# Routing stage of a mixture-of-experts kernel: half-column w1 tiles behind the gather, xs in three pieces, w1 in four, a new split of the evictions, idle products

## The chip, the cores and the metric

One Trainium2 chip (trn2), one of its cores. The metric is the device time of one execution in microseconds (us); several executions of the kernel before were timed, and one execution was profiled. PE is TensorE, DVE VectorE, ACT ScalarE, POOL GpSimd, SP SyncE; PEld is the weight load of a matmul.

## What is computed

A gated cross-attention block, then a mixture of eight experts with capacity routing, on 16 batches of 128 tokens and 256 dimensions, in fp32.

```python
x = x + jnp.tanh(g_xattn[0]) * _L0_xattn_ref(_layernorm(x), ctx, ctx, Wq, bq, Wk, bk, Wv, bv, Wo, bo)   # 16 heads of 16
x = x + jnp.tanh(g_ffn[0]) * _L0_ffn_ref(_layernorm(x), router_w, w1, b1, w2, b2)
...
capacity = max(1, int(Sz * CAP_FACTOR / E) + 1)          # 33 of 128 tokens per expert and batch
scores = softmax(einsum('bsd,ed->bse', x, router_w))
gate_vals, sel_idx = top_k(swapaxes(scores, 1, 2), capacity)
tokens = x[b_idx, sel_idx]                               # 8 experts x 33 tokens of each batch
h = gelu(einsum('becd,edh->bech', tokens, w1) + b1)      # 256 -> 1024
y = einsum('bech,ehd->becd', h, w2) + b2                 # 1024 -> 256
out = zeros_like(x).at[b_idx, sel_idx].add(y * gate_vals[..., None])
```

## The kernel before, in words

Each engine has its own program, written out by hand in program order; semaphores are the only order between engines. Products in fp32 accuracy are made of three passes: both operands are split into a high part (rounded to fp32r, a copy on ACT) and a low part (the rest, a subtraction on POOL or DVE), and `product` (L1285 to L1292) issues high by high (L1288), high by low (L1290) and low by high (L1292).

The program has four parts: the projections, the attention of the 16 batches, the **routing**, and the experts with the scatter behind them. The change lies in the routing, between the last attention batches and the first products of expert 0:

1. *Scores.* PE makes the last router logits (`router_products`, L1454, bank 7). DVE takes the row maximum (L1176), subtracts it (L1177), computes the last four tokens' 1/std and shift from ACT's root (`ln2_inverse`, L1145 and L1146; the root is L778), multiplies (L1180); ACT takes the exponential (L827); DVE makes the softmax (L1182 to L1184). PE transposes the scores (L1530).
2. *Selection.* DVE takes the 33 highest of each row in five rounds (L1192, L1195), marks and ranks them (L1196 to L1199). PE transposes the ranks (L1532). DVE compares them with the slot numbers, two batches at a time: `hot_rows` writes the one-hot matrix `onehot` in eight steps (L1205).
3. *Tokens.* Meanwhile ACT normalizes each batch (`norm_tokens`, L788) and rounds it (`high_tokens`, L792, `tok_hi`); POOL makes `tok_lo` (L588). Each of four buffers `x2n` is used again after POOL is done with it. ACT also rounds all of expert 0's w1 in one instruction (`high_w1(0)`, L818, after token batch 10), and POOL makes its low part in one instruction behind all 16 `tok_lo` (`split_w1(0)`, L595).
4. *Gather.* PE multiplies, batch by batch, the tokens with the one-hot matrix: four matmuls of 264 columns per batch (L1542), into one of three pairs of PSUM banks, 2 and 3, 4 and 5, or 6 and 7. A batch waits for its one-hot columns, its `tok_lo` and for the eviction of the batch three before it (`selected`). The evictions to `xsel` (`batch_out`) are shared out by the table `DVE_OUT`: batches 9, 11, 13 and 15 on DVE (L1219), the other twelve on ACT (L831).
5. *xs of expert 0.* The gathered columns are split again: ACT makes `xs_hi` (L845) and DVE `xs_lo` (L1223), in two pieces: batches 0 to 11 (`EARLY`) and 12 to 15.
6. *Expert 0.* PE waits for both xs pieces and all of `w1_lo`, then makes eight tiles `m` of the hidden layer, each in two column halves `n` of 264 columns (half 0 is batches 0 to 7, half 1 is batches 8 to 15), in banks 0 and 1 or 2 and 3; ACT applies the GELU (L862), after a table load (L855); DVE splits h (L1248, L1249). The transposes of the one-hot matrix (L1557, L1558) and the second layer follow.

Experts 1 to 7 go through the same `stage_f` with whole xs and whole w1. SP loads the next expert's w1 as soon as `w1_lo` of the present one is done (L492), and its w2 likewise (L494). Behind `w1_lo` POOL has `gate_parts` (L600 to L603) and `hot_b` (L607).

The wait that starts expert 0 on PE, and the rule of the banks in the gather:

```python
pe.wait_ge(xslo_ready, e + 2)
pe.wait_ge(w1lo_ready, e + 1)
...
ins = pe.matmul(ps[:, 2 * (b % 3 + 1) + k, 0:SLOTS], part[:, b, k * P:k * P + P], onehot[:, b, :], ...)
```

## Time and profile before

| | |
|---|---|
| median of 3 timed runs | 418.3 us (417.02 to 419.3) |
| profiled execution | 418.0 us, span 416.3 us, so 1.7 us lie outside the span |
| PE, PEld busy | 373.0 us (90%), 360.5 us (87%) |
| DVE, ACT, POOL busy | 296.6 us (71%), 266.9 us (64%), 176.2 us (42%) |
| chain that ended last | PE 71%, DVE 14%, ACT 5%, issue 5%, DMA 2% |
| DMA | 48.95 MB, mean 118 GB/s |

The span is cut into 40 slices of 10.4 us, one digit each (busy share in tenths, 9 is 90% or more). Apart from the start and the end, PE has less than that in two places, around 52 to 83 us and around 156 to 198 us, and in both the mean granted TensorE clock is lower too. The second place is the routing:

```
PE   2889976899999998277999999999999999999895
PEclk9999996899999999759999999999999999999998
```

A granted clock of 1.00 is the 2.4 GHz level, 0.50 the 1.2 GHz level; a value between is a stretch in which it changed. In the rows, a line number is that of the kernel before, `idle before <-releaser` in brackets is the time for which the engine had nothing to do ahead of this instruction and what ended it. A matmul's duration holds its way through the array; the spacing of the starts is what it costs in a sequence.

### The profile page before, as it was taken

What the parts mean: (1) busy time and instruction counts of PE and PEld (TensorE: products, weight loads), DVE (VectorE), ACT (ScalarE), POOL (GpSimd) and SP (SyncE); (2) the same over time, 40 slices, a digit from 0 to 9 for tenths busy, and PEclk for the clock granted to TensorE, in tenths of its full rate; (3) what the DMA queues carried; (4) which work ended last, traced back from release to release, by engine and by line L of the source; (5) the groups of instructions that cost most, each with busy time, mean ns of one, the idle gap of its engine ahead of it and who ended that gap; (6) DMA issues with size and microseconds to landing.
All of it is one profiled execution on the core that took longest, in us unless ns stands there. A gap on an engine that the chain in (4) does not pass through costs nothing.

```text
span 416.3 us, 11122 instructions
## 1 busy us (share of the span) xinstructions
PE 373.0 (90%) x3787; PEld 360.5 (87%) x3787; DVE 296.6 (71%) x677; ACT 266.9 (64%) x493; POOL 176.2 (42%) x158
## 2 busy tenths in 40 slices
PE   2889976899999998277999999999999999999895
PEld 2789976888988887277999999999999999999795
DVE  6699977889888988665927558292855739283684
ACT  4389976888888888996625446353545535351695
POOL 3156676877777786566040310404040130400154
PEclk9999996899999999759999999999999999999998
DMA  7558999557758560002041322404132230300022
GB/s 224 172 161 220 259 256 267 148 156 207 194 166 204 153 240 27 28 0 102 2 126 79 101 101 60 142 0 144 57 101 101 89 113 0 100 1 0 22 93 90
DMA packets 39626, 48.95 MB, mean 118 GB/s; under 512 B 3534, under 2 KB 33452, under 8 KB 39596
## 3 DMA queue, kind: packets, MB, share of 16 engines
q1 hardware_dynamic: 37964, 46.99, 37.8%
q10 hardware_dynamic: 1632, 1.57, 1.3%
q8 instruction: 17, 0.28, 0.3%
q14 instruction: 13, 0.11, 0.1%
HBM read 34.79 MB, written 8.39 MB: 104 GB/s over the span
## 4 chain that ended last, share of the span: by engine, by line
PE 71%; DVE 14%; ACT 5%; issue 5%; DMA 2%; DVEq 0%; ACTq 0%; SPq 0%; POOL 0%; POOLq 0%
PE ps L1288 18%; PE ps L1292 18%; PE ps L1290 18%; DVE mneg L991 6%; PE ps L1353 3%; PE ps L1542 3%; PE ps L1605 2%; PE ps L1620 2%; PE ps L1391 1%; PE ps L1392 1%; ACT yrow_hi L898 1%; DMA cin<-in_ctx_dram 1%; PE ps L1454 1%; DMA wraw<-in_L_xattn_Wk_dram 1%; PE ps L1557 1%
## 5 line engine op out<-in xcount | busy, mean ns | idle before, releaser
L595 POOL TENSOR_TENSOR w_lo<-w1raw,w_hi 128x2048 fp32r<-128x2048 f32 x8 | 36.8, 4602 | 131.0 <-ACT w_hi L818 131.0
L576 POOL TENSOR_TENSOR p_lo<-p,p_hi 128x512 f16<-128x512 f32 x64 | 74.5, 1169 | 22.6 <-ACT p_hi L749 22.2
L862 ACT ACTIVATE h<-ps,const_t 128x528 f32<-128x528 f32 x64 | 44.7, 700 | 40.7 <-PE ps L1292 40.7
L1260 DVE TENSOR_SCALAR xsel<-ps,const_t 128x528 f32 (+1 forms) x16 | 12.3, 769 | 59.6 <-PE ps L1292 59.6
L1288 PE MATMUL ps<-xs_hi,w_hi 128*128 128x264 f32 x256 | 51.8, 283 | 3.0 <-DVE xs_lo L1223 2.7
L1288 PE MATMUL ps<-h_hi,w_hi 128*128 128x264 f32 x256 | 52.8, 288 | 0.0
L1290 PE MATMUL ps<-h_lo,w_hi 128*128 128x264 f32 x256 | 52.1, 285 | 0.0
L1292 PE MATMUL ps<-h_hi,w_lo 128*128 128x264 f32 x256 | 52.1, 285 | 0.0
L1290 PE MATMUL ps<-xs_lo,w_hi 128*128 128x264 f32 x256 | 51.9, 284 | 0.0
L1292 PE MATMUL ps<-xs_hi,w_lo 128*128 128x264 f32 x256 | 51.8, 283 | 0.0
L991 DVE TENSOR_REDUCE mneg<-ps 128x4 f32<-128x512 f32 x64 | 43.4, 684 | 5.3 <-PE ps L1353 4.6
L1249 DVE TENSOR_TENSOR h_lo<-h,h_hi 128x528 fp32r<-128x528 f32 x64 | 45.4, 709 | 2.2
L823 ACT ACTIVATE w_hi<-w2raw 128x2048 fp32r<-128x2048 f32 x8 | 15.4, 1920 | 47.2 <-PE ps L1292 47.2
L741 ACT ACTIVATE p<-ps 128x512 f32<-128x512 f32 x64 | 37.8, 590 | 7.5 <-PE ps L1392 7.5
L1288 PEld LDWEIGHTS ps<-xs_hi,w_hi 128*128 128x128 f32 x256 | 39.4, 188 | 3.4 <-DVE xs_lo L1223 2.9
L749 ACT ACTIVATE p_hi<-p 128x512 f16<-128x512 f32 x64 | 40.2, 629 | 1.1
L1288 PEld LDWEIGHTS ps<-h_hi,w_hi 128*128 128x128 f32 x256 | 39.7, 189 | 0.0
L1292 PEld LDWEIGHTS ps<-xs_hi,w_lo 128*128 128x128 f32 x256 | 39.7, 189 | 0.0
L1290 PEld LDWEIGHTS ps<-h_lo,w_hi 128*128 128x128 f32 x256 | 39.7, 188 | 0.0
L1292 PEld LDWEIGHTS ps<-h_hi,w_lo 128*128 128x128 f32 x256 | 39.6, 188 | 0.0
L1290 PEld LDWEIGHTS ps<-xs_lo,w_hi 128*128 128x128 f32 x256 | 39.4, 188 | 0.0
L1248 DVE CAST h_hi<-h 128x528 fp32r<-128x528 f32 x64 | 27.7, 433 | 15.2 <-ACT h L862 14.4
(195 smaller groups left out, 1041.5 us busy)
## 6 DMA issues: line engine op xcount, KB each, us to landing
w1raw<-in_L_ffn_w_dram SPq DMA_DIRECT2D x8, 1024.0 KB, 4.9
w2raw<-in_L_ffn_w_dram SPq DMA_DIRECT2D x8, 1024.0 KB, 5.5
...
```

The lines of the kernel that those rows point to most:

```text
L576: pool.tensor_tensor(p_lo[r][:, heads, :], p32[:, g], p_hi[r][:, heads, :], ALU.subtract).then_inc(plo_ready, 1)
L595: pool.tensor_tensor(w1_lo[:], w1raw[:], f32(w1_hi[:]), ALU.subtract).then_inc(w1lo_ready, 1)
L741: act.activation(p32[:, g].rearrange("p h t -> p (h t)"), ps[:, g % 2, :], ACT.Exp, scale=float(DK) ** -0.5).then_inc(exp_done, 1)
L749: act.activation(p_hi[r][:, GH * g:GH * g + GH, :], p32[:, g], ACT.Copy).then_inc(phi_ready, 1)
L823: act.activation(w2_hi[:], w2raw[:], ACT.Copy).then_inc(w2hi_ready, 1)
L862: act.activation(h32[m % 2][:], ps[:, 2 * (m % 2):2 * (m % 2) + 2, 0:HALF], ACT.Gelu, bias=b1_col(e, m)).then_inc(gelu_done, 1)
L991: dve.tensor_reduce(mneg[u % 2][:, GH * g:GH * g + GH], ps[:, 5 + g % 2, :].rearrange("p (h t) -> p h t", h=GH), AX, ALU.max, negate=True) ...
L1248: step.then_wait(dve.tensor_copy(h_hi[:, m], h32[m % 2][:]))
L1249: dve.tensor_tensor(h_lo[:, m], h32[m % 2][:], f32(h_hi[:, m]), ALU.subtract).then_inc(hlo_ready, 1)
L1288: pe.matmul(outs[j], hi, rhs_hi[j], start=first, stop=False)
L1290: pe.matmul(outs[j], hi, rhs_lo[j], start=False, stop=False)
L1292: ins = pe.matmul(outs[j], lo, rhs_hi[j], start=False, stop=last)
```

## The change

- *Idle products.* `idle_products(count, bank, columns)` issues matmuls of the bf16 identity with 512 columns of the constant `head_row` into bank 3, which nothing reads: 4 behind the last router products, 10 behind the transpose of the scores, 2 behind the transpose of the ranks.
- *`ln2_inverse`* of the last four batches stands ahead of the wait for the logits instead of behind L1177.
- *w1 of expert 0* is split in four pieces of 256 columns. ACT rounds pieces 0 and 1 (`first_w1`) in the end of the attention, ahead of `norm_tokens(0)`, and pieces 2 and 3 behind token batch 9's rounding; POOL makes the low parts of pieces 0 and 1 ahead of all `tok_lo`, of 2 and 3 behind them. One piece of token work (`norm_tokens(4)`, `high_tokens(3)`) goes behind the score chain on ACT.
- *Evictions.* Batches 5, 7, 9, 11, 12 and 15 are DVE's, the other ten ACT's; on ACT they stand between the last three batches' token work. The gather begins with banks 6 and 7 (`gather_bank`), so that batch 15 ends there.
- *xs of expert 0* is made in three pieces: batches 0 to 7, 8 to 12 and 13 to 15. On DVE the first piece stands ahead of the last batch's eviction.
- *Expert 0's first products.* `hidden(m, ns)` makes tile m for the column halves `ns`. Behind the gather PE makes half 0 of tiles 0 and 1, on piece 0 of xs and of w1; then it waits for all of xs and makes half 1 of these two tiles, then tiles 2 to 7 whole, each pair of tiles on its own w1 piece.
- For the other experts the semaphore `w1lo_ready` counts by four, with one instruction as before.

```diff
-EARLY = 12
+XS_PIECES = [(0, 8), (8, 13), (13, 16)]
-DVE_OUT = (9, 11, 13, 15)
+DVE_OUT = (5, 7, 9, 11, 12, 15)
+W1_PIECES = 4
+    def gather_bank(b):
+        return 2 * ((b + 2) % 3 + 1)
...
         # SyncE, stage_f
-            need(sp, w1lo_ready, e)
+            need(sp, w1lo_ready, W1_PIECES * e)
...
         # GpSimd
+        def first_w1(n):
+            pool.wait_ge(w1hi_ready, n + 1)
+            pool.tensor_tensor(w1_piece(w1_lo, n), w1_piece(w1raw, n), f32(w1_piece(w1_hi, n)), ALU.subtract).then_inc(w1lo_ready, 1)
+        first_w1(0)
+        first_w1(1)
         low_tokens(0, NB)
-        split_w1(0)
+        first_w1(2)
+        first_w1(3)
...
         # ScalarE
         high_o(end, 2)
+        first_w1(0)
+        x2t_out(end, 1, C_BANKS[1], 0)
+        first_w1(1)
         norm_tokens(0)
-        x2t_out(end, 1, C_BANKS[1], 0)
+        high_o(end, 3)
...
-        norm_tokens(4)
-        high_tokens(3)
         x2t_out(end, 3, C_BANKS[3], 0)
         ln2_root(FIRST, NB)
...
-        for b in range(5, NB):
+        for b in range(4, 13):
             norm_tokens(b)
             high_tokens(b - 1)
             if b == 10:
-                high_w1(0)
-            if b >= NB - 3:
-                batch_out(b - (NB - 3))
-        high_tokens(NB - 1)
+                first_w1(2)
+                first_w1(3)
+        high_tokens(12)
...
+        batch_out(0)
+        norm_tokens(13)
+        batch_out(1)
+        high_tokens(13)
...
+        batch_out(10)
+        first_xs(0)
+        batch_out(13)
+        batch_out(14)
+        first_xs(1)
+        first_xs(2)
         act.activation(table_of[:, 2:3], eps[:], ACT.Gelu)
...
         # VectorE
+        ln2_inverse(FIRST, NB, 2)
         dve.wait_ge(logit_done, NB)
...
-        ln2_inverse(FIRST, NB, 2)
         dve.wait_ge(ln2_ready, NB)
...
-        for b in DVE_OUT:
+        for b in DVE_OUT[:-1]:
             batch_out(b)
-        low_xs(0, slice(0, EARLY))
-        low_xs(0, slice(EARLY, NB))
+        first_xs(0)
+        batch_out(DVE_OUT[-1])
+        first_xs(1)
+        first_xs(2)
...
         # TensorE
+        def idle_products(count, bank, columns):
+            for n in range(count):
+                pe.matmul(ps[:, bank, 0:columns], ident_b[:], head_row[:, 0:columns // P, :], start=True, stop=True)
...
         router_products(end, 3)
+        idle_products(4, 3, 4 * P)
         pe.wait_ge(score_ready, 1)
         pe.transpose(ps[:, 0, 0:P], score[:].rearrange("p b e -> p (b e)"), ident[:]).then_inc(score_tr, 1)
+        idle_products(10, 3, 4 * P)
         pe.wait_ge(rank_ready, 1)
         pe.transpose(ps[:, 1, 0:P], rank[:], ident[:]).then_inc(rank_tr, 1)
+        idle_products(2, 3, 4 * P)
...
         def stage_f(e):
-            pe.wait_ge(xslo_ready, e + 2)
-            pe.wait_ge(w1lo_ready, e + 1)
+            first = is_known(e) and e == 0
+            if first:
+                pe.wait_ge(w1lo_ready, 1)
+                pe.wait_ge(xslo_ready, 1)
+                hidden(0, [0])
+                selected(pe, 14)
+                hidden(1, [0])
+            pe.wait_ge(xslo_ready, e + len(XS_PIECES))
+            if not first:
+                pe.wait_ge(w1lo_ready, W1_PIECES * (e + 1))
             for m in range(MH):
+                if first and m % (MH // W1_PIECES) == 0:
+                    pe.wait_ge(w1lo_ready, m * W1_PIECES // MH + 1)
                 need(pe, gelu_done, MH * e + m - 1)
-                outs = [ps[:, 2 * (m % 2) + n, 0:HALF] for n in range(2)]
...
+                hidden(m, [1] if first and m < 2 else [0, 1]).then_inc(h_done, 1)
```

PE's program between the last router products (`const_t,x2t`) and the gather (`onehot`), before:

```order
L1454 MATMUL ps<-const_t,x2t_182 128x8 x2
L1530 MATMUL ps<-ident,score 128x128
L1532 MATMUL ps<-ident,rank 128x128
L1542 MATMUL ps<-onehot,tok_hi 128x264
L1542 MATMUL ps<-onehot,tok_lo 128x264
```

and now:

```order
L1498 MATMUL ps<-const_t,x2t_182 128x8 x2
L1375 MATMUL ps<-head_row,ident_b 128x512 x4
L1575 MATMUL ps<-ident,score 128x128
L1375 MATMUL ps<-head_row,ident_b 128x512 x10
L1578 MATMUL ps<-ident,rank 128x128
L1375 MATMUL ps<-head_row,ident_b 128x512 x2
L1589 MATMUL ps<-onehot,tok_hi 128x264
```

The two transposes stay where they were; 16 products of 512 columns stand between them.

ACT's program from the last token batches (`x2n` is `norm_tokens`, `tok_hi` is `high_tokens`) over the evictions (`xsel<-ps`) to `xs_hi`, before:

```order
L788 ACTIVATE x2n_122<-x2r_180,shift_of,rstd_75 128x256 [waits x2_ready,tlo_ready,ln2_ready]
L792 ACTIVATE tok_hi<-x2n_121 128x256 [waits x2n_act]
L831 ACTIVATE xsel<-ps 128x2x264 [waits gather_done]
L792 ACTIVATE tok_hi<-x2n_122 128x256 [waits x2n_act]
L831 ACTIVATE xsel<-ps 128x2x264 [waits gather_done] x8
L845 ACTIVATE xs_hi<-xsel 128x2x396 [waits sel_dve,sel_act]
L831 ACTIVATE xsel<-ps 128x2x264 [waits gather_done]
L845 ACTIVATE xs_hi<-xsel 128x2x132 [waits sel_dve,sel_act]
L855 ACT_TABLE_LOAD
```

and now:

```order
L852 ACTIVATE xsel<-ps 128x2x264 [waits gather_done] x2
L805 ACTIVATE x2n_121<-x2r_179,shift_of,rstd_75 128x256 [waits x2_ready,tlo_ready,ln2_ready]
L852 ACTIVATE xsel<-ps 128x2x264 [waits gather_done]
L809 ACTIVATE tok_hi<-x2n_121 128x256 [waits x2n_act]
L852 ACTIVATE xsel<-ps 128x2x264 [waits gather_done]
L805 ACTIVATE x2n_122<-x2r_180,shift_of,rstd_75 128x256 [waits x2_ready,tlo_ready,ln2_ready]
L852 ACTIVATE xsel<-ps 128x2x264 [waits gather_done]
L809 ACTIVATE tok_hi<-x2n_122 128x256 [waits x2n_act]
L852 ACTIVATE xsel<-ps 128x2x264 [waits gather_done]
L864 ACTIVATE xs_hi<-xsel 128x2x264 [waits sel_dve,sel_act]
L852 ACTIVATE xsel<-ps 128x2x264 [waits gather_done] x2
L864 ACTIVATE xs_hi<-xsel 128x2x165 [waits sel_dve,sel_act]
```

The token work of the last batches now stands behind evictions that wait for the gather, and the first `xs_hi` stands ahead of the last two evictions of ACT.

PE's program at the end of the gather and the start of expert 0's products, before:

```order
L1542 MATMUL ps<-onehot_118,tok_hi_128 128x264
L1542 MATMUL ps<-onehot_118,tok_lo_130 128x264
L1288 MATMUL ps<-xs_hi_132,w1_hi_124 128x264 [waits w1lo_ready,xslo_ready]
L1288 MATMUL ps<-xs_hi_132,w1_hi_124 128x264
L1290 MATMUL ps<-xs_lo_133,w1_hi_124 128x264 x2
```

and now (rows that repeat are left out between the three waits):

```order
L1589 MATMUL ps<-onehot_118,tok_lo_130 128x264
L1327 MATMUL ps<-xs_hi_132,w1_hi_124 128x264 [waits xslo_ready,w1lo_ready]
L1329 MATMUL ps<-xs_lo_133,w1_hi_124 128x264
...
L1327 MATMUL ps<-xs_hi_132,w1_hi_124 128x264 [waits sel_dve,sel_act]
...
L1327 MATMUL ps<-xs_hi_132,w1_hi_124 128x264 [waits w1lo_ready,xslo_ready]
```

One wait for everything has become three: for the first pieces, for the eviction of batch 13 (whose banks tile 1 takes), and, 12 products later, for the rest of xs.

## Rows read from the trace of the kernel before

**Rows 1.** Stretches: us, busy of PE, PEld, DVE, ACT, POOL, granted clock, DMA.

```profile
191.00:193.40 2.40, 0.00 (x0) 0.00 (x0) 2.39 (x3) 1.95 (x4) 2.32 (x4) 1.00 0.64 239
206.00:416.30 210.30, 204.16 (x1726) 202.65 (x1724) 127.39 (x247) 102.66 (x158) 47.26 (x29) 0.99 0.23 75
```

**Rows 2.** Chain that ended last, 169 to 194 us: start, us, what.

```profile
180.06 10.69 PE ps L1542 x64
190.77 0.71 DVE xsel L1219
191.48 1.92 DVE xs_lo L1223 x2
```

**Rows 3.** Timeline of PE: start, duration, instruction, idle before and its releaser.

```profile
168.76 0.44 PE L1446 MATMUL ps<-ident,x2r 128*128 128x128 f32 x2 [0.23 <-DVE x2r L1085]
...
173.07 0.48 PE L1530 MATMUL ps<-ident,score 128*128 128x128 f32 x1 [2.79 <-DVE score L1184]
178.69 0.48 PE L1532 MATMUL ps<-ident,rank 128*128 128x128 f32 x1 [5.14 <-DVE rank L1199]
...
180.42 0.42 PE L1542 MATMUL ps<-onehot,tok_lo 128*128 128x264 f32 x1
180.64 0.42 PE L1542 MATMUL ps<-onehot,tok_hi 128*128 128x264 f32 x1
...
190.33 0.28 PE L1542 MATMUL ps<-onehot,tok_hi 128*128 128x264 f32 x1
190.45 0.28 PE L1542 MATMUL ps<-onehot,tok_lo 128*128 128x264 f32 x1
193.45 0.51 PE L1288 MATMUL ps<-xs_hi,w_hi 128*128 128x264 f32 x2 [2.71 <-DVE xs_lo L1223]
```

**Rows 4.** Half-microsecond stretches in which the granted clock changes (columns of rows 1).

```profile
65.50:66.00 0.50, 0.00 (x0) 0.00 (x0) 0.50 (x1) 0.50 (x2) 0.50 (x2) 0.96 1.23 335
76.00:76.50 0.50, 0.50 (x17) 0.50 (x16) 0.36 (x2) 0.50 (x1) 0.50 (x1) 0.80 0.00 0
171.50:172.00 0.50, 0.00 (x0) 0.00 (x0) 0.24 (x1) 0.22 (x2) 0.00 (x0) 0.78 0.00 0
185.00:185.50 0.50, 0.50 (x4) 0.50 (x4) 0.00 (x0) 0.50 (x2) 0.50 (x1) 0.57 0.00 0
```

**Rows 5.** Timeline of PE around the other fall of the clock.

```profile
67.66 0.37 PE L1381 MATMUL ps<-ident,mneg 128*16 128x128 f32 x1 [3.07 <-DVE mneg L991]
```

**Rows 6.** Timeline of DVE in the routing, and one xs_lo of a later expert.

```profile
170.32 0.29 DVE L1176 TENSOR_REDUCE lmax<-ps 128x16 f32<-128x128 f32 x1 [0.94 <-PE ps L1454]
...
170.97 0.18 DVE L1145 RECIPROCAL rstd<-std 128x4 f32<-128x4 f32 x1
...
171.45 0.29 DVE L1180 TENSOR_TENSOR logits<-logits,rstd 128x128 f32<-128x128 f32 x1
...
179.21 5.01 DVE L1205 TENSOR_TENSOR onehot<-ps,slot_no 128x528 fp32r<-128x528 f32 x8 [0.57 <-PE ps L1532]
...
191.40 1.23 DVE L1223 TENSOR_TENSOR xs_lo<-xsel,xs_hi 128x792 fp32r<-128x792 f32 x1
...
208.91 1.25 DVE L1223 TENSOR_TENSOR xs_lo<-xsel,xs_hi 128x1056 fp32r<-128x1056 f32 x1
```

**Rows 7.** Timeline of ACT in the routing.

```profile
169.51 0.29 ACT L778 ACTIVATE std<-mean_var,eps 128x4 f32<-128x4 f32 x1
...
176.78 1.90 ACT L818 ACTIVATE w_hi<-w1raw 128x2048 fp32r<-128x2048 f32 x1
...
184.71 3.15 ACT L831 ACTIVATE xsel<-ps 128x528 f32<-128x528 f32 x6
```

**Rows 8.** Timeline of POOL behind the tokens.

```profile
185.58 4.61 POOL L595 TENSOR_TENSOR w_lo<-w1raw,w_hi 128x2048 fp32r<-128x2048 f32 x1
...
191.73 2.15 POOL L607 CAST hot_b<-onehot 128x528 bf16<-128x528 f32 x2
...
216.02 0.62 POOL L607 CAST hot_b<-onehot  x1
```

More of the change, by code:

```diff
@@ L792, in high_tokens, with first_w1 @@
             act.activation(tok_hi[:, b, :], x2n[b % 4][:], ACT.Copy).then_inc(thi_ready, 1)
+        def first_w1(n):
+            act.wait_ge(w1_landed, 16)
+            act.activation(w1_piece(w1_hi, n), w1_piece(w1raw, n), ACT.Copy).then_inc(w1hi_ready, 1)
         end = NB // 4 - 1
@@ L817, in high_w1 @@
             need(act, h_done, MH * e)
-            act.activation(w1_hi[:], w1raw[:], ACT.Copy).then_inc(w1hi_ready, 1)
+            act.activation(w1_hi[:], w1raw[:], ACT.Copy).then_inc(w1hi_ready, W1_PIECES)
         def high_w2(e):
@@ L845, in high_xs, with first_xs @@
             act.activation(per_batch(xs_hi[:])[:, :, batches], of_expert(xsel, e)[:, :, batches], ACT.Copy).then_inc(xshi_ready, 1)
-        for b in range(3, NB):
-            if b not in DVE_OUT:
-                batch_out(b)
-            if b == EARLY:
-                selected(act, EARLY)
-                high_xs(0, slice(0, EARLY))
-        selected(act, NB)
-        high_xs(0, slice(EARLY, NB))
+        def first_xs(n):
+            selected(act, XS_PIECES[n][1])
+            high_xs(0, slice(*XS_PIECES[n]))
+        batch_out(0)
+        norm_tokens(13)
+        batch_out(1)
+        high_tokens(13)
+        batch_out(2)
+        batch_out(3)
+        norm_tokens(14)
+        batch_out(4)
+        high_tokens(14)
+        batch_out(6)
+        norm_tokens(15)
+        batch_out(8)
+        high_tokens(15)
+        batch_out(10)
[4 more added lines that the diff above has]
+        first_xs(2)
         act.activation(table_of[:, 2:3], eps[:], ACT.Gelu)
@@ L1218, in batch_out, with low_xs, first_xs @@
             dve.wait_ge(gather_done, b + 1)
-            dve.tensor_copy(xsel[:, :, b, :], ps[:, 2 * (b % 3 + 1):2 * (b % 3 + 2), 0:SLOTS]).then_inc(sel_dve, 1)
-        def low_xs(e, batches=slice(0, NB)):
-            dve.wait_ge(xshi_ready, 1 if batches.start == 0 and batches.stop < NB else e + 2)
+            dve.tensor_copy(xsel[:, :, b, :], ps[:, gather_bank(b):gather_bank(b) + 2, 0:SLOTS]).then_inc(sel_dve, 1)
+        def low_xs(e, batches=slice(0, NB), piece=len(XS_PIECES) - 1):
+            dve.wait_ge(xshi_ready, e + piece + 1)
             dve.tensor_tensor(per_batch(xs_lo[:])[:, :, batches], of_expert(xsel, e)[:, :, batches],
                               per_batch(f32(xs_hi[:]))[:, :, batches], ALU.subtract).then_inc(xslo_ready, 1)
-        for b in DVE_OUT:
+        def first_xs(n):
+            low_xs(0, slice(*XS_PIECES[n]), n)
+        for b in DVE_OUT[:-1]:
             batch_out(b)
-        low_xs(0, slice(0, EARLY))
-        low_xs(0, slice(EARLY, NB))
+        first_xs(0)
+        batch_out(DVE_OUT[-1])
+        first_xs(1)
+        first_xs(2)
         def cut_gates(i, c):
@@ L1541, in _ @@
                 for part in (tok_hi, tok_lo):
-                    ins = pe.matmul(ps[:, 2 * (b % 3 + 1) + k, 0:SLOTS], part[:, b, k * P:k * P + P], onehot[:, b, :],
+                    ins = pe.matmul(ps[:, gather_bank(b) + k, 0:SLOTS], part[:, b, k * P:k * P + P], onehot[:, b, :],
                                     start=(part is tok_hi), stop=(part is tok_lo))
@@ L1560, in turn_hot, with hidden @@
             ins.then_inc(hot_turned, 1)
-        def stage_f(e):
-            pe.wait_ge(xslo_ready, e + 2)
-            pe.wait_ge(w1lo_ready, e + 1)
+        def hidden(m, ns):
+            outs = [ps[:, 2 * (m % 2) + n, 0:HALF] for n in ns]
+            for k in range(KD):
+                ins = product(outs, w1_hi[:, k, m * P:m * P + P], w1_lo[:, k, m * P:m * P + P],
+                              [xs_hi[:, k, halves[n]] for n in ns], [xs_lo[:, k, halves[n]] for n in ns], k == 0, k == KD - 1)
+            return ins
+        def stage_f(e):
+            first = is_known(e) and e == 0
[8 more added lines that the diff above has]
+                pe.wait_ge(w1lo_ready, W1_PIECES * (e + 1))
             for m in range(MH):
+                if first and m % (MH // W1_PIECES) == 0:
+                    pe.wait_ge(w1lo_ready, m * W1_PIECES // MH + 1)
                 need(pe, gelu_done, MH * e + m - 1)
-                outs = [ps[:, 2 * (m % 2) + n, 0:HALF] for n in range(2)]
-                for k in range(KD):
-                    ins = product(outs, w1_hi[:, k, m * P:m * P + P], w1_lo[:, k, m * P:m * P + P],
-                                  [xs_hi[:, k, s] for s in halves], [xs_lo[:, k, s] for s in halves], k == 0, k == KD - 1)
-                ins.then_inc(h_done, 1)
+                hidden(m, [1] if first and m < 2 else [0, 1]).then_inc(h_done, 1)
             pe.wait_ge(parts_ready, 1)
```

11 lines of the change are left out of this document (6 added, 5 removed).

## The prediction

> **What bounds the kernel now.** I read the stretches first. Behind the routing PE is busy for 204.2 of 210.3 us [rows 1]: the experts are bound by PE, so time that the routing gives up is kept to the end. In the routing PE is not the bound throughout, and I read the chain of waits from 169 to 194 us: the softmax and the 33 highest on DVE, then the gather on PE (10.69 us for 64 matmuls), one eviction and 1.92 us of `xs_lo` on DVE, then expert 0's first product [rows 2]. PE's timeline shows what that means for it: it waits 2.79 us for the scores, 5.14 us for the ranks and, counted from where its last gather matmul has been fed (190.45 + 0.12), 2.88 us for xs [rows 3].
>
> The third view is the granted clock. It fell to 1.2 GHz at about 171.78 (0.78 is the mean of the stretch 171.5 to 172) and came back to 2.4 GHz at about 185.43 [rows 4]. So the first 24 gather matmuls cost 0.22 us each, the last 40 cost 0.12 us, by the spacing of their starts [rows 3]. Before the fall PE had been idle since 170.28; the rise came 5.4 us after the gather began. The other fall, at 65.96, lies in a PE gap of 3.07 us, and there the rise took from 67.66 to 76.2, 8.6 us [rows 4, 5].
>
> **The change part by part**, against the profiled execution's own 418.0 us (the median of the runs shown is 418.3, 0.3 more).
>
> *1. The score chain.* `ln2_inverse` moves ahead of the logits. It takes 171.45 - 170.97 = 0.48 us on DVE; ACT's root is done at 169.80 [rows 7], and DVE is idle for 0.94 us up to 170.32 [rows 6], so it fits just under that idle time. Gain 0.48. If the root came later, up to 0.48 would be lost again. The four idle products end before the scores are there. Their price has no row: by columns, 512 for 264, I estimate 0.24 us at full clock and 0.43 at half, so 1.0 to 1.7 us inside a wait of 2.79. If they hold the clock up to the scores, the transpose takes 0.22 instead of 0.48 [rows 3]. Bounds 0 and 0.26, taken 0.2. The gather starts 0.65 earlier, at 179.4.
>
> *2. The ten and the two idle products.* Ten take 2.4 us at full clock (4.3 at half), up to about 175.2 of a wait that now ends near 178.0. Nothing queued on PE is delayed, and a gap of 2.8 us is left in place of 5.14. Does the clock fall in it? Three PE gaps are nearest: 2.79 us (fell), 3.07 (fell), 2.71 at 190.7 (did not) [rows 3 to 5]; behind the last the clock stayed at 1.00 [rows 1]. Two of three fell, so I take the fall. Then the two products behind the rank transpose run at half clock, 0.9 us, beside the first one-hot step (5.01/8 = 0.63 us and a start-up [rows 6]); they cost 0 to 0.2, taken 0.
>
> *3. The gather.* With the clock at half and rising 5.4 us after its start as before, 24 x 0.22 + 40 x 0.12 is again about 10.2 us, 10.7 with its ends. The evictions must keep up: at half clock a batch takes 0.88 us, at full 0.49; an eviction is 0.52 on ACT (3.15/6) [rows 7] and 0.71 on DVE [rows 2], and ten on ACT and six on DVE are 5.3 and 4.3 us. DVE can evict nothing until the one-hot steps are done, about 183.6; its first batch, 5, is gathered about 184.7 then. On ACT the last token batches stand behind evictions that wait for the gather; at half clock that is slack. Gain 0; the gather ends at about 190.1.
>
> *4. The gap behind the gather*, the main term. The first piece of xs holds batches 0 to 7, evicted long before. Its `xs_hi` has the elements of one eviction, 0.5 us on ACT, under the gather; its `xs_lo` is 0.6 to 0.7 us by 1.25 us for 1056 elements [rows 6], behind batch 12's eviction of 0.71. Batch 12 is gathered 1.5 us ahead of the end, so the piece is there when PE is; I leave 0.1. Then 12 products of 0.12 give PE 1.46 us of its own work. Meanwhile batch 15's eviction (0.71), its `xs_hi` and its `xs_lo` (each 0.25 to 0.4 by the same row) need 1.5 us behind the end of the last matmul, so PE waits 0.1 to 0.2. To that comes what POOL does to DVE: `xs_lo` of 792 elements took 1.23 us beside POOL, where 1056 take 1.25 alone, and two `hot_b` casts took 2.15 where one takes 0.62 [rows 6, 8]. At 0.3 for the two last pieces together, PE waits 0.4. Gain 2.88 - 0.1 - 0.4 = 2.4, between 1.3 (rival 3) and 2.75.
>
> *5. Expert 0.* The GELU's table load stands behind the last `xs_hi`, and tile 2 waits for the first GELU; tiles 0 and 1 now give less cover. 0 to 0.3, taken 0.1 as a loss.
>
> *6. w1 in pieces.* On ACT two pieces (1.90/4 and a start, about 0.53 us each [rows 7]) take the place of a token batch ahead of the scores, two stand where the whole w1 was: 0.2 us more in all, in a stretch with slack. On POOL two of 1.15 us (4.61/4 [rows 8]) go ahead of `tok_lo`, which nobody needs until 179; two follow it. The last is done about when `w1_lo` was before, so SP's load of the next w1 starts no later, and gate_parts and hot_b behind it on POOL are not late either. 0.
>
> **Sum**: 0.65 + 2.4 - 0.1 = 2.95, so 418.0 - 3.0 = **415.0 us**.
>
> **The rivals.**
>
> 1. *The idle products hold the clock.* For it: the gap of 2.71 us that did not fall [rows 1, 3]; against it the two that did. Then the gather would need only 16 x 0.49 = 7.8 us on PE, but now the evictions bind: three bank pairs, each 0.49 for the matmuls, 0.16 until the last is out, 0.5 to 0.7 for the eviction, and at the start ACT is still at its token work. I put the gather at 9.3 us, 1.4 less: 413.7, down to 413.3. The Trainium skill, "TensorE: Matmul & The Clock Gate", section "Why this matters for your kernels", warns of idle gaps between bursts of matmuls as what halves the clock; by it this would be the case if the gap that is left is short enough, and the rows stand on both sides of that.
> 2. *A long half-clock stretch*, as at 67.66: the rise takes 8.6 us, 39 matmuls at half instead of 24, 15 x 0.1 = 1.5 us: 416.5. For it, the rows at 76; against it, that this same gather had its clock back in 5.4.
> 3. *POOL stands in xs_lo's way.* Its last two w1 pieces now fall on the end of the gather; a piece is 1.15 us, and if `xs_lo` waits for a whole one, PE's start is that much later: 416.1. For it, the stretched casts and `xs_lo` [rows 6, 8]; against it, the gather ends late enough that the pieces may be through. The Trainium skill, "SBUF — State Buffer", section "SBUF: two separate sides", says that a VectorE instruction with two SBUF inputs and a GpSimd one exclude each other for the whole instruction. By that rule the loss would be up to this piece; the stretched rows agree with it.
> 4. *Slower: the clock does not rise in the gather.* If waits for evictions break up PE's work, all 64 matmuls may run at half: 64 x 0.22 = 14.1 us, to 193.5, where the first product started before, and the products behind it cost double until the rise. From a rise later than about 14 us behind the gather's start the kernel is slower; at 16 us by about 1.3: 419.3. Against it: at half clock the evictions are quicker than PE.
> 5. *The change does not do what it says*: the first piece is not ready early, because the counts that guard it wait for a late eviction. Then only term 1 and a little of 4 are left: 417.3.
>
> **How the numbers follow.** Forecast 0.50, rivals 0.22, 0.10, 0.10, 0.04, 0.04. The range 413.3 to 416.7 takes in the forecast's own bounds (413.9 to 416.2), most of rival 1, rival 3 and half of rival 2, and leaves out under 0.2. A measurement of this kernel can tell about 0.5%, 2.1 us, from no change: faster is below 416.2. The forecast, rival 1, six tenths of rival 3 and four tenths of rival 2 lie there: 0.82. Slower is rival 4: 0.04. The rest, 0.14, is the same.
>
> **What would show it.** Right: the gather starts near 179.4; granted clock 0.50 in a stretch before it and back by 186; first w1 product within 0.3 us of the last gather matmul; a second wait behind 12 products of under 0.6; batch 12's and 15's evictions on DVE directly behind their matmuls. Wrong: a clock of 1.00 from 165 on (rival 1); a rise after 187 (2, 4); `xs_lo` starting behind its releaser, at the end of a POOL `w1_lo` piece (3); the first product behind the last eviction (5). The forecast is wrong if the time from the last gather matmul to tile 2 is not shorter by 2 us, whatever the sum says.

## The result: 415.4 us, and the profile after

The changed kernel took 415.42 us in the median of 15 runs (413.09 to 416.43), the kernel before 417.84 in 15 runs of the same set; the ratio is 0.9933, 95% interval 0.9913 to 0.9953. The forecast was 415.0. The table sets the two profiled executions side by side (416.13 us with a span of 414.4, against 418.0 and 416.3). Each number is a difference of two rows of the timelines; they are counted from the row maximum of the logits on DVE, since that began at 170.32 before and 169.90 after, and at 170.91 in a second profile of the changed kernel (f1), so the change did not do it. The last two rows lie at the end of the program: the first transpose that turns the experts' outputs back into rows, and the scatter of the third batch behind it.

| us | before | after | difference | forecast |
|---|---|---|---|---|
| row maximum to scores | 2.41 | 1.93 | -0.48 | -0.48 |
| row maximum to gather | 9.74 | 9.56 | -0.18 | -0.65 |
| gather, first to last matmul | 10.39 | 9.90 | -0.49 | 0 |
| last gather matmul to the second layer of expert 0 | 15.88 | 13.55 | -2.33 | -2.3 |
| of that, up to tile 2 | 6.02 | 3.94 | -2.08 | -2.3 |
| second layer to the first transpose of the end | 180.00 | 180.02 | 0 | 0 |
| that transpose to the third scatter | 6.80 | 8.42 | +1.62 | 0 |

Up to the second layer the change gained 3.0 us, as the sum said, but in two of its three places by another amount. PE's timeline of the changed kernel (the bracket is the idle time before, and what ended it):

```profile
172.17 0.48 PE L1575 MATMUL ps<-ident,score 128*128 128x128 f32 x1 [1.43 <-DVE score L1218]
172.44 3.65 PE L1375 MATMUL ps<-head_row,ident_b 128*128 128x512 bf16 x10
178.24 0.33 PE L1578 MATMUL ps<-ident,rank 128*128 128x128 f32 x1 [2.15 <-DVE rank L1233]
178.40 0.93 PE L1375 MATMUL ps<-head_row,ident_b 128*128 128x512 bf16 x2
179.46 0.56 PE L1589 MATMUL ps<-onehot,tok_hi 128*128 128x264 f32 x1
...
181.58 0.42 PE L1589 MATMUL ps<-onehot,tok_lo 128*128 128x264 f32 x1
181.80 0.35 PE L1589 MATMUL ps<-onehot,tok_hi 128*128 128x264 f32 x1
181.99 0.28 PE L1589 MATMUL ps<-onehot,tok_lo 128*128 128x264 f32 x1
...
189.36 0.28 PE L1589 MATMUL ps<-onehot,tok_lo 128*128 128x264 f32 x1
189.62 0.36 PE L1327 MATMUL ps<-xs_hi,w_hi 128*128 128x264 f32 x1
...
191.03 0.28 PE L1331 MATMUL ps<-xs_hi,w_lo 128*128 128x264 f32 x1
191.41 0.39 PE L1327 MATMUL ps<-xs_hi,w_hi 128*128 128x264 f32 x1
...
193.30 0.48 PE L1327 MATMUL ps<-xs_hi,w_hi 128*128 128x264 f32 x2 [0.15 <-ACT h L896]
...
196.43 0.48 PE L1327 MATMUL ps<-xs_hi,w_hi 128*128 128x264 f32 x2
...
202.91 0.48 PE L1327 MATMUL ps<-h_hi,w_hi 128*128 128x264 f32 x2
```

L1375 are the idle products. Against [rows 3] the reader is to see four things: the scores' transpose still takes 0.48; the gather starts at 179.46, and its matmuls are 0.22 apart up to 181.58 and 0.12 from 181.99 on; the first product follows the last gather matmul by 0.26, of which 0.12 is that matmul, where it was 3.00; and behind the twelve half-column products PE waits again from 191.15 to 191.41 and, for the GELU, from about 192.98 to 193.30, where tile 2 begins. Tile 2, and behind it tile 4, which begins at 196.43 above, in the kernel before:

```profile
196.47 0.41 PE L1288 MATMUL ps<-xs_hi,w_hi 128*128 128x264 f32 x2
...
199.82 0.51 PE L1288 MATMUL ps<-xs_hi,w_hi 128*128 128x264 f32 x2 [0.28 <-ACT h L862]
```

The granted clock in stretches (columns: the stretch, its length, busy us and instructions of PE, PEld, DVE, ACT and POOL, then the granted clock, DMA share, GB/s):

```profile
171.50:172.00 0.50, 0.00 (x0) 0.00 (x0) 0.43 (x3) 0.50 (x3) 0.00 (x0) 0.70 0.00 0
175.00:175.50 0.50, 0.50 (x4) 0.26 (x3) 0.43 (x3) 0.50 (x2) 0.43 (x2) 0.89 0.00 0
178.50:179.00 0.50, 0.50 (x3) 0.00 (x1) 0.40 (x1) 0.50 (x2) 0.32 (x1) 0.53 0.00 0
181.50:182.00 0.50, 0.50 (x5) 0.50 (x4) 0.50 (x2) 0.50 (x2) 0.00 (x0) 0.56 0.00 0
386.50:387.00 0.50, 0.50 (x5) 0.47 (x6) 0.50 (x3) 0.32 (x1) 0.00 (x0) 0.74 0.00 0
387.00:390.00 3.00, 3.00 (x16) 2.90 (x15) 2.12 (x6) 1.83 (x5) 0.43 (x1) 0.50 0.00 0
390.00:390.50 0.50, 0.50 (x5) 0.50 (x5) 0.00 (x0) 0.50 (x2) 0.29 (x1) 0.85 0.00 0
```

A value between 0.50 and 1.00 marks a change of level. The clock fell near 171.70, as in [rows 4], rose among the ten idle products, fell again at 178.5, and rose at 181.9, which is 2.5 us behind the gather's start and not 5.4. It fell once more from 386.7 to 390.2, in the end stage, where it had stayed at 1.00 before: that is the +1.62. DVE and then POOL, same columns as PE's timeline:

```profile
169.70 0.16 DVE L1180 SCALAR_TENSOR_TENSOR shift_of<-mean_var,rstd 128x4 f32<-128x4 f32 x1
169.90 0.29 DVE L1211 TENSOR_REDUCE lmax<-ps 128x16 f32<-128x128 f32 x1
...
177.00 0.86 DVE L1232 TENSOR_TENSOR_SCAN rank<-ones,chosen 128x128 f32<-128x128 f32 x1
...
188.73 0.74 DVE L1257 TENSOR_TENSOR xs_lo<-xsel,xs_hi 128x528 fp32r<-128x528 f32 x1
...
190.30 1.05 DVE L1257 TENSOR_TENSOR xs_lo<-xsel,xs_hi 128x330 fp32r<-128x330 f32 x2
...
172.06 5.51 POOL L598 TENSOR_TENSOR tok_lo<-x2n,tok_hi 128x256 fp32r<-128x256 f32 x7 [2.44 <-ACT tok_hi L809]
...
187.62 3.01 POOL L602 TENSOR_TENSOR w_lo<-w1raw,w_hi 128x512 fp32r<-128x512 f32 x2
```

The shift of `ln2_inverse` (169.70) is now done ahead of the row maximum. The scan that makes the ranks takes 0.86, where it took 0.42 at 177.89 before. It lies beside the seventh of the `tok_lo` that POOL made from 172.06 to 177.57; before there were six, and POOL was through ahead of the scan, at 177.68.

### The profile page after: what moved, and what is told of

It reads as the page before. It is cut to its first block, busy times and chain, and to the rows that moved or that the text cites. A ratio compares the mean times of both kernels' runs of the same rounds, so it can differ in the third digit from the quotient of the medians.

```text
span 414.4 us, 11171 instructions
## 1 busy us (share of the span) xinstructions
PE 380.0 (92%) x3802; PEld 362.7 (88%) x3803; DVE 298.4 (72%) x680; ACT 267.3 (65%) x495; POOL 176.8 (43%) x161
## 4 chain that ended last, share of the span: by engine, by line
PE 69%; DVE 14%; ACT 7%; issue 5%; DMA 2%; POOL 1%; DVEq 1%; SPq 0%; ACTq 0%; POOLq 0%
PE ps L1327 18%; PE ps L1331 17%; PE ps L1329 17%; DVE mneg L1025 5%; PE ps L1397 3%; PE ps L1666 2%; PE ps L1681 2%; PE ps L1589 2%; PE ps L1435 1%; PE ps L1436 1%; ACT yrow_hi L932 1%; DMA wraw<-in_L_xattn_Wk_dram 1%; ACT x2n L805 1%; PE ps L1498 1%; PE ps L1604 1%
## 5 line engine op out<-in xcount | busy, mean ns | idle before, releaser
L611 POOL TENSOR_TENSOR w_lo<-w1raw,w_hi 128x2048 fp32r<-128x2048 f32 x7 | 32.2, 4603 | 127.9 <-ACT w_hi L839 127.9
```

Source lines behind the costliest of these rows:

```text
L611: pool.tensor_tensor(w1_lo[:], w1raw[:], f32(w1_hi[:]), ALU.subtract).then_inc(w1lo_ready, W1_PIECES)
```

## Experiments

All ratios are to the kernel before, timed beside each kernel; the profile numbers are worked out as in the table above. "Second layer" is counted from the row maximum.

| kernel | ratio, 95% interval | scan | gather starts | gather | last gather matmul to second layer | second layer |
|---|---|---|---|---|---|---|
| before | | 0.42 | 9.74 | 10.39 | 15.88 | 36.01 |
| changed | 0.9933 (0.9913 to 0.9953) | 0.86 | 9.56 | 9.90 | 13.55 | 33.01 |
| changed again (f1) | 0.9914 (0.9884 to 0.9945) | 0.87 | 9.71 | 9.89 | 13.54 | 33.14 |
| whole tiles (e3) | 0.9977 (0.9944 to 1.0011) | 0.86 | 9.55 | 9.63 | 15.19 | 34.37 |
| w1 whole (e4) | 1.0019 (0.9990 to 1.0048) | 0.87 | 9.56 | 10.05 | 17.96 | 37.57 |
| evictions as before (f3) | 0.9966 (0.9945 to 0.9988) | 0.87 | 9.56 | 10.54 | 14.67 | 34.77 |
| no idle products (e1) | 0.9924 (0.9899 to 0.9948) | 0.87 | 9.71 | 10.41 | 13.62 | 33.74 |
| before plus idle products (e2) | 0.9985 (0.9958 to 1.0012) | 0.42 | 9.62 | 10.06 | 16.72 | 36.40 |
| twenty idle products (e5) | 0.9910 (0.9878 to 0.9943) | 0.87 | 9.57 | 9.41 | 13.53 | 32.51 |
| w1 pieces earlier (e6) | 0.9881 (0.9853 to 0.9910) | 0.42 | 9.26 | 9.91 | 13.50 | 32.67 |
| ln2_inverse back (e7) | one run | 0.87 | 10.05 | 9.92 | 13.55 | 33.52 |
| e5 and e6 together (e8) | 0.9879 (0.9852 to 0.9907) | 0.43 | 10.83 | 9.44 | 13.52 | 33.79 |
| tokens first (f2) | 0.9931 (0.9902 to 0.9960) | 0.42 | 9.26 | 10.06 | 13.98 | 33.30 |
| f2, idle in the end (f4) | 0.9911 (0.9880 to 0.9943) | 0.42 | 9.27 | 10.04 | 14.01 | 33.32 |

An interval is some 0.5% or 2 us wide. By time e4 is clear of the changed kernel, e3 and f3 overlap its interval, and e6 and e8 lie just below its first one and overlap that of f1; smaller steps are read from the profiles, and a profile is one execution. In the two of the changed kernel the second layer starts at 33.01 and 33.14. They differ in the clock, though: it fell at 171.70 in one, 1.80 behind the row maximum, and at 168.73 in f1, 2.18 ahead of it and ahead of the idle products. So a step of a tenth or two between two kernels here may be no more than that.

**The half tiles undone (e3).**

```diff
-                pe.wait_ge(xslo_ready, 1)
-                hidden(0, [0])
                 selected(pe, 14)
-                hidden(1, [0])
...
-                hidden(m, [1] if first and m < 2 else [0, 1]).then_inc(h_done, 1)
+                hidden(m, [0, 1]).then_inc(h_done, 1)
```

> The changed kernel with tiles 0 and 1 of expert 0 made whole behind all of xs, as before the change; evictions, the three pieces of xs, the four of w1 and the idle products stay. Theory: the gap from the last gather matmul to the first product grows from 0.26 to about 2.0 us (xs_lo's last piece ends near 191.4), 12 products of 0.12 us fall out of it, the wait of tile 2 for the GELU (0.3) goes: the second layer starts 1.1 to 1.5 us later and the kernel is 1.1 to 1.5 us slower than the changed one. Rival: the table load of the GELU sets tile 2's start, and the half tiles are worth only the 0.3 us or less.

The first product started 2.30 us behind the last gather matmul, and the second layer 1.23 to 1.36 later than in the changed kernel, inside the theory's 1.1 to 1.5; the table load is no rival. The theory's sum had no place for the gather, which took 9.63 here, 0.27 less; behind it the half tiles are worth 1.64 (15.19 against 13.55). PE's timeline of this kernel:

```profile
189.11 0.28 PE L1589 MATMUL ps<-onehot,tok_lo 128*128 128x264 f32 x1
191.41 0.48 PE L1327 MATMUL ps<-xs_hi,w_hi 128*128 128x264 f32 x2 [2.02 <-DVE xs_lo L1257]
```

**w1 of expert 0 in one piece (e4).**

```diff
 # GpSimd
-        first_w1(0)
-        first_w1(1)
         low_tokens(0, NB)
...
-        first_w1(2)
-        first_w1(3)
+        split_w1(0)
 # ScalarE, ahead of the scores
-        first_w1(0)
-        first_w1(1)
 # ScalarE, behind norm_tokens(10) and high_tokens(9)
-                first_w1(2)
-                first_w1(3)
+                high_w1(0)
```

> The changed kernel with expert 0's w1 in one piece at its old places (ACT behind token batch 10, POOL behind all tok_lo); half tiles, evictions, xs pieces and idle products stay. Theory: w1_lo starts behind the last tok_lo, near 187.6, and takes 4.6 to 5.2 us, so the first product waits for it until 192.2 to 192.8 in place of 189.6; the second wait (0.26) and tile 2's wait (0.3) go; the second layer starts 2.0 to 2.7 us later, which takes back nearly all of the change's gain. Rival: w1_lo is worth nothing in pieces, since POOL has it done when xs is there: within 0.3 us of the changed kernel.

It cost 4.4 to 4.6 us, twice what the theory said, and took back the whole gain (ratio 1.0019). DVE's, POOL's and PE's timeline:

```profile
188.87 3.99 DVE L1251 TENSOR_TENSOR xs_lo<-xsel,xs_hi 128x528 fp32r<-128x528 f32 x1
...
187.75 4.54 POOL L609 TENSOR_TENSOR w_lo<-w1raw,w_hi 128x2048 fp32r<-128x2048 f32 x1
...
189.49 0.28 PE L1583 MATMUL ps<-onehot,tok_lo 128*128 128x264 f32 x1
193.01 0.56 PE L1321 MATMUL ps<-xs_hi,w_hi 128*128 128x264 f32 x1 [3.23 <-DVE xs_lo L1251]
```

And the clock of this kernel behind that start, in stretches as above:

```profile
193.00:196.00 3.00, 2.99 (x13) 3.00 (x14) 1.25 (x3) 1.86 (x3) 2.54 (x6) 0.50 0.77 257
196.00:196.50 0.50, 0.50 (x4) 0.50 (x4) 0.00 (x0) 0.00 (x0) 0.00 (x0) 0.62 1.11 459
```

PE's first product waited for `xs_lo` last, as its bracket says, and `w1_lo` had come shortly before. The first piece of `xs_lo`, 0.74 in the changed kernel, took 3.99: it ended at 192.86, 0.57 behind the end of POOL's `w_lo` at 192.29. So it stood behind POOL's instruction for all that was left of that one's time. That is the mechanism of rival 3 of the prediction, but it adds only those 0.57 us: `w1_lo` alone would have held PE up to 192.29, as the theory said. The larger part of what the theory lacked is the clock. Behind PE's wait of 3.23 us the products ran at half clock up to about 196.4, some 3.4 us, in which PE did what takes 1.7 at full clock.

**The evictions shared as before (f3).**

```diff
-DVE_OUT = (5, 7, 9, 11, 12, 15)
+DVE_OUT = (9, 11, 13, 15)
...
+        batch_out(5)      # ScalarE, behind batch_out(4)
+        batch_out(7)      # behind batch_out(6)
-        batch_out(13)
+        batch_out(12)
```

> The changed kernel with the sharing of the evictions from before: 9, 11, 13 and 15 on DVE, the other twelve on ACT, in the order of the batches and between the token batches as now. Theory: ACT sets the pace of the gather's second half, and two more evictions of 0.52 us on it lengthen the gather by 0.6 to 1.3 us, to 10.5 to 11.2, and the second layer's start with it. Rival: the gather is held by PE and DVE, ACT has the slack, and the gather stays within 0.2 us of 9.90: the new sharing is then worth nothing.

The gather took 10.54, the lower end of the theory's range. And the kernel lost another 1.1 behind it, which neither theory expected. DVE's and POOL's timeline:

```profile
190.43 1.69 DVE L1259 TENSOR_TENSOR xs_lo<-xsel,xs_hi 128x528 fp32r<-128x528 f32 x1
...
189.04 2.51 POOL L602 TENSOR_TENSOR w_lo<-w1raw,w_hi 128x512 fp32r<-128x512 f32 x2
```

POOL's two w1 pieces of about 1.26 each end near 190.3 and at 191.55; `xs_lo` was due at 190.43 and ended at 192.12, 0.57 behind the second piece, the same 0.57 as in e4. Here the first product's own piece of `w1_lo` was long done, so this is the mechanism of rival 3 by itself: `xs_lo` lost 0.95 (1.69 less 0.74), where that rival put up to 1.15.

**Without idle products (e1), and idle products alone (e2).** e1 is the changed kernel less these three calls; e2 is the kernel before with them, at the same places.

```diff
-        idle_products(4, 3, 4 * P)
...
-        idle_products(10, 3, 4 * P)
...
-        idle_products(2, 3, 4 * P)
```

> The changed kernel without its 16 idle products; all else stays. Theory: what they brought is an earlier rise of the clock in the gather (2.5 us after its start instead of 5.4), so without them the rise comes 4 to 6 us into the gather, some 20 to 26 matmuls cost 0.22 us instead of 11, and the gather, 9.90 us from its first to its last matmul, takes 10.3 to 10.7; the second layer of expert 0 starts 0.4 to 0.8 us later, at 203.5 to 203.9 on the changed kernel's clock of events, and the kernel is 0.3 to 0.8 us slower than the changed one. First rival: evictions set the pace of the gather whatever the clock is, and the gather stays within 0.15 us of 9.90. Second rival: the forecast's own, that idle products are worth nothing, 0 both in the clock and in the gather.

> The kernel before plus the 16 idle products alone. Theory: the clock rises nearer to the gather's start (2 to 3 us behind it instead of 5.4), and the gather takes 10.0 to 10.4 us from first to last matmul instead of 10.39 as before; the score transpose still runs at half clock, 0.48 us; the whole gains 0 to 0.4 us and cannot be told from 0 by time. Rival: the clock holds from the scores into the gather (all 64 matmuls at 0.12 us), and since the evictions of this kernel are mostly ACT's, the gather takes 9.2 to 9.6: 0.8 to 1.2 us faster.

In e1 the clock came back 5.2 us behind the gather's start at 178.93 (0.90 in the stretch below), 24 matmuls went at half clock, the gather took 10.41, and the second layer started 0.60 to 0.73 later than in the changed kernel. So the idle products bring about 0.6 us in the profile, which the ratios, 0.9924 without and 0.9933 with them, are too wide to show. The stretch of its clock with the rise:

```profile
184.00:184.50 0.50, 0.50 (x6) 0.50 (x6) 0.06 (x1) 0.50 (x2) 0.00 (x0) 0.90 0.00 0
```

In e2 they shortened the gather by 0.33, too. But then, in PE's timeline of that kernel:

```profile
188.77 0.28 PE L1550 MATMUL ps<-onehot,tok_lo 128*128 128x264 f32 x1
191.32 0.52 PE L1288 MATMUL ps<-xs_hi,w_hi 128*128 128x264 f32 x2 [2.27 <-DVE xs_lo L1223]
```

and in the stretches of its clock:

```profile
192.50:193.00 0.50, 0.50 (x6) 0.50 (x5) 0.00 (x0) 0.00 (x0) 0.00 (x0) 0.82 0.96 393
195.00:195.50 0.50, 0.50 (x4) 0.50 (x4) 0.11 (x1) 0.00 (x0) 0.00 (x0) 0.50 0.00 0
```

PE had been idle for 2.27 us and busy again for 1.5 when the clock fell at about 192.8, and the second layer came 0.39 later than before. Behind the wait of 2.71 of the kernel before it had not fallen [rows 1, 3]. The half tiles of the change close that gap. Whether they save such a fall too is not shown: in e3, with a wait of 2.02 at this place, it did not come.

**Twenty idle products in place of ten (e5).**

```diff
-        idle_products(10, 3, 4 * P)
+        idle_products(20, 3, 4 * P)
```

> The changed kernel with twenty idle products instead of ten behind the transpose of the scores, so that PE has no gap of more than about 0.2 us up to the ranks. Theory: the clock that rose among the idle products does not fall again, all 64 gather matmuls run at the 2.4 GHz level, but the last two thirds of the gather go at the pace of the evictions and of the last token batches on ACT, so that of the 1.1 us that the 11 half-clock matmuls cost only 0.2 to 0.6 comes back: gather 9.3 to 9.7 us in place of 9.90. The idle products end within 0.2 us of the ranks. First rival: PE sets the gather's pace, and it takes 8.8 us or less. Second rival: the clock falls all the same ahead of the gather, and nothing changes (9.9 or more, a granted clock of 0.50 in it).

PE's timeline of e5, and then its stretches:

```profile
172.82 5.52 PE L1375 MATMUL ps<-head_row,ident_b 128*128 128x512 bf16 x20
178.62 0.34 PE L1578 MATMUL ps<-ident,rank 128*128 128x128 f32 x1 [0.28 <-DVE rank L1233]
```

```profile
175.00:179.50 4.50, 4.11 (x19) 1.58 (x17) 3.73 (x14) 4.50 (x12) 3.18 (x5) 1.00 0.00 0
179.50:182.00 2.50, 2.15 (x16) 2.00 (x16) 2.50 (x5) 1.98 (x5) 1.73 (x3) 1.00 0.00 0
```

The products reached up to the ranks, and the clock stayed at 1.00 from 175 to the end of the gather. All 64 matmuls ran at full clock, and the gather took 9.41: 0.5 less, as the theory had it, and not the 1.1 by which the matmuls were shorter.

**POOL out of the scan's way (e6), and ln2_inverse back (e7).** e6 puts ACT's w1 pieces 2 and 3 one token batch earlier; e7 puts the call of `ln2_inverse` behind the subtraction. The two edits:

```diff
-            if b == 10:
+            if b == 9:
                 first_w1(2)
...
-        ln2_inverse(FIRST, NB, 2)
         dve.wait_ge(logit_done, NB)
...
         step.then_wait(dve.tensor_tensor(logits[:], raw_logits, ..., ALU.subtract))
+        ln2_inverse(FIRST, NB, 2)
```

> The changed kernel with ACT's w1 pieces 2 and 3 behind token batch 8 instead of 9, so that POOL has no tok_lo beside the scan that makes the ranks. Theory: DVE's scan took 0.86 instead of 0.42 us because the seventh tok_lo on POOL, which the change moved behind the scores, lay beside it; now the scan takes 0.42 to 0.45, the ranks come 0.4 us earlier, and the gather starts 11.2 us behind the last x2r on DVE instead of 11.66. Rival: the scan is slow for another reason (the idle products on PE, or its own data), and stays at 0.86 with the gather's start at 11.66.

> The changed kernel with ln2_inverse back behind the subtraction of the maximum. Theory: the scores come 0.48 us later, but the scan then begins where POOL's seventh tok_lo ends and takes 0.42 to 0.55 instead of 0.86, so that the ranks come only 0.05 to 0.2 us later than in the changed kernel: what the move of ln2_inverse gained was lost again in the scan. Rival: the scan stays at 0.86 and the ranks come 0.48 us later.

DVE's and POOL's timeline, first of e6, then of e7:

```profile
176.45 0.42 DVE L1232 TENSOR_TENSOR_SCAN rank<-ones,chosen 128x128 f32<-128x128 f32 x1
...
171.51 4.72 POOL L598 TENSOR_TENSOR tok_lo<-x2n,tok_hi 128x256 fp32r<-128x256 f32 x6 [2.45 <-ACT tok_hi L809]
177.35 3.02 POOL L598 TENSOR_TENSOR tok_lo<-x2n,tok_hi 128x256 fp32r<-128x256 f32 x4 [1.11 <-ACT tok_hi L809]
```

```profile
176.93 0.87 DVE L1232 TENSOR_TENSOR_SCAN rank<-ones,chosen 128x128 f32<-128x128 f32 x1
...
172.00 5.52 POOL L598 TENSOR_TENSOR tok_lo<-x2n,tok_hi 128x256 fp32r<-128x256 f32 x7 [3.28 <-ACT tok_hi L809]
```

With POOL idle the scan took 0.42, the gather started 0.30 to 0.45 earlier and the second layer 0.34 to 0.47: shown. For e7 the theory was wrong: the scan stayed at 0.87 and the loss at 0.38 to 0.51. It had left out that on ACT the token batches stand behind the exponential, so that they, and POOL's seventh `tok_lo` (up to 177.52), move later with the scores.

**Both together (e8), and the token batches first (f2, f4).** e8 has the edits of e5 and e6. f2 has that of e6, and the first one below, on ACT; f4 is f2 and the second one, on PE.

```diff
-        batch_out(0)
         norm_tokens(13)
-        batch_out(1)
         high_tokens(13)
-        batch_out(2)
-        batch_out(3)
+        batch_out(0)
         norm_tokens(14)
-        batch_out(4)
+        batch_out(1)
+        batch_out(2)
         high_tokens(14)
-        batch_out(6)
+        batch_out(3)
         norm_tokens(15)
-        batch_out(8)
+        batch_out(4)
         high_tokens(15)
+        batch_out(6)
+        batch_out(8)
...
         turn_rows(1)
+        idle_products(4, 4, 4 * P)
```

> The changed kernel with both: twenty idle products, and ACT's w1 pieces 2 and 3 one token batch earlier. Theory: the two gains stand in sequence (0.4 us at the ranks, 0.2 to 0.6 in the gather), and PE's second layer of expert 0 starts 0.4 to 0.9 us earlier than in the changed kernel, counted from the last x2r (34.2 to 34.7 in place of 35.11); since the idle products now end 0.3 to 0.4 us behind the ranks, up to 0.3 of it may be lost. Rival: the gather is bound by ACT's token batches from its start on, the earlier start is waited off in it, and the second layer starts within 0.15 us of 35.11.

> The changed kernel with ACT's w1 pieces 2 and 3 behind token batch 8, and with ACT's last three token batches ahead of the evictions they stood behind (batch 13 ahead of the eviction of batch 0, where ACT had waited 1.00 us for the gather; 14 and 15 one or two evictions sooner). Theory: ACT sets the gather's pace, so that the 1.0 us that it waited for the gather's first batch comes out of it: the gather takes 9.1 to 9.5 us in place of 9.90, the ranks come 0.3 to 0.4 us earlier, and the second layer of expert 0 starts 0.7 to 1.2 us earlier than in the changed kernel, counted from the row maximum of the logits (33.01). Rival: the gather goes at PE's pace (the half-clock matmuls and the waits for one-hot columns), and takes 9.8 or more; then only the 0.3 of the ranks comes.

> As f2_tokens_first, and with four idle products (bank 4) behind the transposes of scatter batches 0 and 1 in the end stage, in PE's wait of 1.16 us for the first rows. Theory: they fill 0.85 us of that wait and delay nothing; where the clock would have fallen in the end stage, which cost 1.6 us in 3 of 10 profiles so far, it does not, so the time is lower by 0 to 0.5 us in the median, which no timing here can tell, and the third scatter comes 6.7 to 6.9 us behind the first transpose. Rival: the fall comes in spite of them (8.4 us there, a granted clock of 0.50), or they delay the transposes by 0.5 us or more.

In its profile e8 lost what it was to add. PE's timeline:

```profile
171.14 7.29 PE L1375 MATMUL ps<-head_row,ident_b 128*128 128x512 bf16 x20
178.27 0.27 PE L1578 MATMUL ps<-ident,rank 128*128 128x128 f32 x1
```

The scan ended at 176.12, but the twenty products took 7.29 us instead of 5.52, since more of them ran at half clock (it came back 8.2 us behind the row maximum, in e5 4.6), and the ranks' transpose stood behind them until 178.27. A fixed number of idle products is a bet on the clock. The times do not show the loss: the ratio of e8, 0.9879 from four runs, is the lowest of the table. The profiled run has the lowest mean granted clock of the four, 0.971 against 0.973 to 0.982, so the loss may belong to that execution.

f2's gather was no shorter (10.06): its rival was right, and the token work that ACT has ahead of batch 0's eviction doesn't set the pace. Behind the gather it lost 0.48 against e6 besides. DVE's and POOL's timeline:

```profile
188.87 1.48 DVE L1257 TENSOR_TENSOR xs_lo<-xsel,xs_hi 128x330 fp32r<-128x330 f32 x2
...
188.67 1.47 POOL L624 CAST hot_b<-onehot 128x528 bf16<-128x528 f32 x2
```

POOL came to its `hot_b` casts sooner, beside the last two pieces of `xs_lo`, which took 1.48 instead of 1.05. f4 shows that idle products in the end stage delay nothing; the clock did not fall there, but neither did it in f2, so what they are worth stays open.

**The changed kernel again (f1).**

> The changed kernel itself once more, so that the other kernels of this set stand beside it on one chip. Every theory expects 0.991 to 0.996 of the kernel before. What it tells apart: in its first profile the clock fell once more in the end stage (half clock from 386.74 to 390.15, 1.6 us later at the third scatter). If that belongs to the change, it is there again; if it comes and goes with the run, as the theory says, it is there or not with no bearing on the kernel.

The third scatter came 6.81 behind the first transpose: no fall in the end stage. It is in 3 of the 14 profiles (the changed kernel's first, e5, e6, 8.41 to 8.43 there), and all others have 6.80 to 6.82. The same program has it in one profile and not in another, so it comes and goes with the run. Whether the change makes it likelier is open: only two of the 14 are without the change's new order.

## Why the prediction came out as it did

The time was forecast at 415.0 and was 415.4; the sum of 2.95 up to the second layer was 3.0. That is partly luck: the score chain and the gather missed by nearly the same amount, one each way, and so did two parts of the gap behind the gather.

1. *Score chain, forecast 0.65, measured 0.18 (0.03 in f1).* `ln2_inverse` gave its 0.48: the scores came 1.93 instead of 2.41 behind the row maximum, and e7 gives it back. The 0.2 for the scores' transpose did not come: it took 0.47 or 0.48 in all 14 profiles. Here the clock fell in the 1.43 us of PE gap that the four idle products left; in f1 it had fallen ahead of them. And 0.44 was lost in the scan. The ranks' transpose, which was given nothing, gave 0.15: it took 0.33, as the clock was still up there. In f1 it took 0.47, hence the 0.03. The step that failed is the one on w1 in pieces, which moved a token batch behind the scores "in a stretch with slack": ACT had the slack, but the batch came out of POOL beside the scan. e6 shows the price.
2. *Idle products, forecast a fall and a cost of 0.* The fall came. That the clock would then come back 5.4 us behind the gather's start "as before" failed: it came after 2.5. In the other profiles with the same ten products it came for the rest of the gather 1.8 (f1) to 4.2 us (e3) behind its start.
3. *Gather, forecast 0, measured 0.49.* It follows from 2: e1 has 10.41 with 24 matmuls at half clock, the changed kernel 9.90 with about 11, e5 9.41 with none. Less than half of the 0.10 by which a half-clock matmul is longer shows, since evictions bind too: two more of them on ACT cost 0.64 (f3). Nor does the count alone decide. With 8, 10, 11 and 12 at half clock (f1, e6, the changed kernel, e7) the gather takes 9.89 to 9.92; in e3, with about 16 but the first six at full clock, it takes 9.63. So the first batch, with which the evictions begin, may be what counts; that is argued, and so is that the return of the three bank pairs paces the rest (batches 7 to 15 start 0.53 apart).
4. *The gap behind the gather, forecast 2.3 with the GELU's wait, measured 2.33.* The mechanism was right: 0.14 to the first product beside the last matmul's own 0.12 (forecast 0.1), 0.26 at the second wait (0.4). But the GELU's wait was longer, 0.32 where 0.1 was taken, so that tile 2 came 2.08 earlier, barely over the 2 us that the prediction had set as its sign. The other 0.25 had no term: ahead of tile 4 PE waits for a GELU that stands behind ACT's rounding of w2, and that wait fell from 0.45 (199.13 to 199.82, less one row's 0.24) to 0.16. e3 shows that the half tiles make 1.64 of the 2.33.
5. *w1 in pieces, 0.* As a cost that held, but for the scan. The prediction didn't see that term 4 stands on it: with w1 whole behind `tok_lo`, PE gets its weights at 192.29 and `xs_lo` at 192.86, and the whole gain is lost (e4).
6. *Rivals.* 1 is what e5 does; its gather is 0.98 shorter than before, not the 1.4 put on it, and its second layer 0.5 earlier than the changed kernel's. 2, 4 and 5 didn't come. 3 didn't come in the change, by little: the first `xs_lo`, due at 188.73 when the first of POOL's last two w1 pieces was about to end (187.62 + 1.29 = 188.91), took 0.74, and it was the second piece that took 1.75 beside it. e4 and f3 show it. The rule of the Trainium skill, "SBUF — State Buffer", section "SBUF: two separate sides", that such a pair of instructions excludes each other for the whole of the one that began first, agrees with these runs: `xs_lo` ended 0.57 behind POOL's instruction in both and 0.56 behind the first of the two pieces in the changed kernel, and the scan 0.29 behind the `tok_lo`.

That by runs the gain is 2.4 to 2.8 and not 3.0 is within the interval; the 1.62 of the end stage was not in the sum, and belongs to that execution.

Of the versions tried, e5 and e6 are ahead of the changed kernel by 0.3 to 0.6 us at the second layer; by time both beat the kernel before, and whether they beat the changed one is open. Put together with a fixed count of products (e8) they are 0.65 to 0.78 behind it in the profile and ahead by time (0.9879), so that is open too.
